# Class keys of eight items in one sixteen-row product, class values made once and spread through DRAM

## The edit

Class values of all 16 items are made by one product into 16 partitions (`cls_v1`, with the column of ones), stored to DRAM, and read back broadcast into `v1[:, :, 1]` on 128 partitions. The product of the class rows takes its class keys from `cls_v1` with 16 rows at once per group: two small VectorE multiplications lay each row's own weight into its item's column (`x_own`), and a transpose turns that into the stationary operand `xec`. The patch values' addition of the bias is half as wide.

```diff
             x_top = pst.sb("x_top", [ROWS, 2])
             xe = pst.sb("xe", [ROWS, 2, N])
             xet = pst.sb("xet", [128, 2, PADDED])
-            xec = pst.sb("xec", [1, 2, PADDED])
+            x_own = pst.sb("x_own", [ROWS, 2, ITEMS])
+            xec = pst.sb("xec", [ITEMS, 2, ROWS])
+            cls_v1 = pst.sb("cls_v1", [ITEMS, H, W])
             xm = pst.sb("xm", [ROWS, 2, H, W])
             x_den = pst.sb("x_den", [ROWS, 2])
             x_inv = pst.sb("x_inv", [ROWS, 2])
...
             xh_ps = x_bank[0:HALF, 2 * H * W:2 * H * W + 2 * ITEMS].rearrange("p (m b) -> p m b", m=2)
             xo_ps = x_bank[0:HALF, 2 * H * W + 2 * ITEMS:2 * H * W + 4 * ITEMS].rearrange("p (m b) -> p m b", m=2)
             xet_ps = t_bank[:, 0:2 * ROWS].rearrange("p (g i h) -> p g i h", g=2, i=GROUP)
-            xec_ps = t_bank[0:1, 2 * ROWS:4 * ROWS].rearrange("p (g i h) -> p g i h", g=2, i=GROUP)
+            xec_ps = t_bank[0:ITEMS, 2 * ROWS:4 * ROWS].rearrange("p (g r) -> p g r", g=2)
+            cls_v_ps = t_bank[0:ITEMS, 0:D]
+            xn_items = xn[:].rearrange("p j (b n) -> p j b n", n=N)
             projected = pst.sem("projected")
             q_copied = pst.sem("q_copied")
             k_copied = pst.sem("k_copied")
...
             xh_done = pst.sem("xh_done")
             xheads_ready = pst.sem("xheads_ready")
             xo_done = pst.sem("xo_done")
+            cls_v_done = pst.sem("cls_v_done")
+            cls_v_ready = pst.sem("cls_v_ready")
+            cls_v_stored = pst.sem("cls_v_stored")
+            cls_v_spread = pst.sem("cls_v_spread")
+            x_own_ready = pst.sem("x_own_ready")
 
             with pst.block() as block:
+                @block.sync
+                def _(sp):
+                    sp.wait_ge(cls_v_ready, 1)
+                    sp.dma_start(dram["collab_cls"], cls_v1[:].rearrange("p h d -> p (h d)")).then_inc(cls_v_stored, 16)
+                    sp.wait_ge(cls_v_stored, 16)
+                    sp.dma_start(v1[:, :, 1].rearrange("p b h d -> p b (h d)"),
+                                 dram["collab_cls"].unsqueeze(0).broadcast_to([128, ITEMS, H * W])).then_inc(
+                                     cls_v_spread, 16)
+                    sp.wait_ge(cls_v_spread, 16)
+
                 @block.gpsimd
                 def _(pool):
                     pool.memset(qx[:], 0.0).then_inc(zeroed, 1)
...
                     pool.memset(q_all[HALF:R[0], 0, :], 1.0).then_inc(zeroed, 1)
                     pool.wait_ge(zeroed, 2)
                     pool.memset(xet[:], 0.0).then_inc(zeroed, 1)
-                    pool.memset(xec[:], 0.0).then_inc(zeroed, 1)
-                    pool.memset(v1[:, :, :, :, HEAD:], 1.0).then_inc(zeroed, 1)
+                    pool.memset(x_own[:], 0.0).then_inc(zeroed, 1)
+                    pool.memset(v1[:, :, 0, :, HEAD:], 1.0).then_inc(zeroed, 1)
                     pool.wait_ge(loaded, LOADED)
                     pool.wait_ge(zeroed, 5)
                     pool.wait_ge(k_copied, 2)
...
                 @block.tensor
                 def _(pe):
                     pe.wait_ge(loaded, LOADED)
+                    for j in range(2):
+                        mm = pe.matmul(cls_v_ps, xn_items[:, j, :, 0], w_v[:, j, :], start=(j == 0), stop=(j == 1))
+                    mm.then_inc(cls_v_done, 1)
                     for t in range(TILES):
                         tokens = slice(t * TILE, (t + 1) * TILE)
                         if t:
...
                         if b >= 2:
                             pe.wait_ge(v_ready, b - 1)
                         for j in range(2):
-                            pe.matmul(v_ps[:, b % 2, 0:D], xn[:, j, patches(b)], w_v[:, j, :],
-                                      start=(j == 0), stop=(j == 1))
-                        for j in range(2):
-                            mm = pe.matmul(v_ps[:, b % 2, D:2 * D], xn[:, j, b * N:b * N + 1].broadcast_to([HALF, 128]),
-                                           w_v[:, j, :], start=(j == 0), stop=(j == 1))
+                            mm = pe.matmul(v_ps[:, b % 2, 0:D], xn[:, j, patches(b)], w_v[:, j, :],
+                                           start=(j == 0), stop=(j == 1))
                         mm.then_inc(v_done, 1)
 
                     for b in range(4):
...
                     for b in range(4, 10):
                         values(b)
                     pe.wait_ge(xe_ready, 1)
+                    pe.wait_ge(cls_v_ready, 1)
                     for g in range(2):
                         pe.transpose(xet_ps[:, g].rearrange("p i h -> p (i h)"), xe[:, g, 1:N], ident[0:ROWS, 0:ROWS])
-                        mm = pe.transpose(xec_ps[:, g].rearrange("p i h -> p (i h)"), xe[:, g, 0:1],
-                                          ident[0:ROWS, 0:ROWS])
+                    pe.wait_ge(x_own_ready, 2)
+                    for g in range(2):
+                        mm = pe.transpose(xec_ps[:, g], x_own[:, g], ident[0:ROWS, 0:ROWS])
                     mm.then_inc(xet_done, 1)
                     for b in range(10, ITEMS):
                         values(b)
...
                             rows = slice(i * ROWS, (i + 1) * ROWS)
                             pe.matmul(out, xet[:, g, rows], v1[:, b, 0].rearrange("p h d -> p (h d)"),
                                       start=(i == 0), stop=False)
-                            mm = pe.matmul(out, xec[0:1, g, rows], v1[0:1, b, 1].rearrange("p h d -> p (h d)"),
-                                           start=False, stop=(i == GROUP - 1))
+                        mm = pe.matmul(out, xec[:, g], cls_v1[:].rearrange("p h d -> p (h d)"), start=False, stop=True)
                     mm.then_inc(xav_done, 1)
                     pe.wait_ge(xa_ready, 2)
                     for g in range(2):
...
                     act.wait_ge(zeroed, 4)
                     act.wait_ge(xet_done, 1)
                     act.activation(own(xet[:]), xet_ps, ACT.Copy).then_inc(xet_ready, 1)
-                    act.activation(own(xec[:]), xec_ps, ACT.Copy).then_inc(xet_ready, 1)
+                    act.activation(xec[:], xec_ps, ACT.Copy).then_inc(xet_ready, 1)
                     act.wait_ge(xh_done, 1)
                     act.activation(xheads[:], xh_ps, ACT.Copy).then_inc(xheads_ready, 1)
 
...
                 def _(dve):
                     def take_values(b):
                         dve.wait_ge(v_done, b + 1)
-                        dve.tensor_tensor(v1[:, b, :, :, 0:HEAD],
-                                          v_ps[:, b % 2, 0:2 * D].rearrange("p (c h d) -> p c h d", c=2, h=H),
-                                          v_bias[:].rearrange("p (h d) -> p h d", h=H).unsqueeze(1).broadcast_to(
-                                              [128, 2, H, HEAD]), ALU.add).then_inc(v_ready, 1)
-
+                        dve.tensor_tensor(v1[:, b, 0, :, 0:HEAD],
+                                          v_ps[:, b % 2, 0:D].rearrange("p (h d) -> p h d", h=H),
+                                          v_bias[:].rearrange("p (h d) -> p h d", h=H), ALU.add).then_inc(v_ready, 1)
+
+                    dve.memset(cls_v1[:], 1.0).then_inc(cls_v_done, 1)
+                    dve.wait_ge(cls_v_done, 2)
+                    dve.tensor_tensor(cls_v1[:, :, 0:HEAD], cls_v_ps.rearrange("p (h d) -> p h d", h=H),
+                                      v_bias[0:ITEMS].rearrange("p (h d) -> p h d", h=H),
+                                      ALU.add).then_inc(cls_v_ready, 1)
                     for t in range(TILES):
                         dve.wait_ge(projected, t + 1)
                         for m in range(2):
...
                     dve.wait_ge(x_top_ready, 1)
                     dve.tensor_tensor(xe[:], xs_ps, x_top[:].unsqueeze(2).broadcast_to([ROWS, 2, N]),
                                       ALU.subtract).then_inc(x_shifted, 1)
-                    for b in range(4, ITEMS):
+                    for b in range(4, 8):
+                        take_values(b)
+                    dve.wait_ge(xe_ready, 1)
+                    for g in range(2):
+                        dve.tensor_scalar(x_own[:, g, g * GROUP:(g + 1) * GROUP], cls_sum[:], xe[:, g, 0:1], None,
+                                          ALU.mult).then_inc(x_own_ready, 1)
+                    for b in range(8, ITEMS):
                         take_values(b)
                     dve.wait_ge(xav_done, 1)
                     dve.tensor_tensor(xm[:], xav_ps, cls_mask[:].unsqueeze(1).unsqueeze(3).broadcast_to([ROWS, 2, H, W]),
...
     for name, experts, k in ROUTED:
         dram[name + "_xs"] = nc.dram_tensor(name + "_xs", (slots_of(experts, k) * BLK, ROW), F32, kind="Internal").ap()
         dram[name + "_z"] = nc.dram_tensor(name + "_z", (k * T, D), F32, kind="Internal").ap()
+    dram["collab_cls"] = nc.dram_tensor("collab_cls", (ITEMS, 12 * 17), F32, kind="Internal").ap()
     dram["mamba_c"] = nc.dram_tensor("mamba_c", (2, STATES, MT), F32, kind="Internal").ap()
```

## What the kernel has to compute

```python
q_shared = x @ Wq.T
k = x @ Wk.T
v = (x @ Wv.T + bv).reshape(B, N, H, Dh).transpose(0, 2, 1, 3)      # H = 12, Dh = 16
q = jnp.einsum('bnd,hd->bhnd', q_shared, Wmix)
scores = jnp.einsum('bhnd,bmd->bhnm', q, k)
content_bias = jnp.einsum('bmd,hd->bhm', x, Wcb)
attn = jax.nn.softmax((scores + content_bias[:, :, None, :]) * SCALE, axis=-1)
out = jnp.einsum('bhnm,bhmd->bhnd', attn, v)
out = out.transpose(0, 2, 1, 3).reshape(B, N, C)
return out @ Wproj.T + bproj
```

## Baseline

| | before |
|---|---|
| median of 3 runs | 2514.97 us |
| the profiled execution | 2514.3 us |
| its span | 2512.1 us |
| PE (TensorE) busy | 2072.5 us (83%) |
| DVE (VectorE) busy | 1450.2 us (58%) |
| ACT (ScalarE) busy | 1034.4 us (41%) |
| POOL (GpSimd) busy | 1173.6 us (47%) |
| patch-key products of the class rows (L3238) | 32 passes, 13.9 us |
| class-key products of the class rows (L3240) | 32 passes, 14.1 us |
| class-value products (L3207) | 64 passes, 13.0 us |

### Profiler output for the unedited kernel

One profiled execution on the slowest core, in us unless ns is written; L12 is line 12 of the kernel. 1 busy time (PEld: TensorE's weight loads), 2 busy tenths in 40 slices (PEclk: granted clock), 3 DMA queues, 4 the chain that ended last, 5 costly groups with the idle time before them and its releaser, 6 DMA issues. The chain is left out here.

```text
span 2512.1 us, 31265 instructions
## 1 busy us (share of the span) xinstructions
PE 2072.5 (83%) x9966; PEld 1483.5 (59%) x9966; DVE 1450.2 (58%) x2416; ACT 1034.4 (41%) x2286; POOL 1173.6 (47%) x942
## 2 busy tenths in 40 slices
PE   7797519947899999999987669889996999926996
PEld 5576317736555655655544548745674667726995
DVE  6466404443899999999997554631244246541222
ACT  3213103316788888888873343321221023311221
POOL 1200364542789899898896241050143045333221
PEclk9696659966899999999999567789895989957997
DMA  7003123342111111111110000320122000061112
GB/s 281 12 1 85 39 83 93 109 127 64 34 50 37 52 51 42 45 51 52 44 42 18 27 12 1 77 63 1 50 66 64 1 1 1 1 182 58 37 38 84
DMA packets 74219, 136.64 MB, mean 54 GB/s; under 512 B 13697, under 2 KB 61008, under 8 KB 69133
## 3 DMA queue, kind: packets, MB, share of 16 engines
q1 hardware_dynamic: 59982, 109.12, 14.6%
q0 software_dynamic: 14080, 25.53, 3.0%
HBM read 91.36 MB, written 46.28 MB: 55 GB/s over the span
## 5 line engine op out<-in xcount | busy, mean ns | idle before, releaser
L1983 POOL TENSOR_TENSOR mamba_seen<-mamba_state,mamba_c_all 128x774 f32<-128x774 f32 x256 | 440.6, 1740 | 85.1 <-DVE mamba_state L2280 81.5
L2280 DVE TENSOR_TENSOR_SCAN mamba_state<-mamba_decay,mamba_inject_ps 128x774 f32<-128x774 f32 x256 | 450.0, 1758 | 1.9 <-ACT mamba_decay L2189 1.9
L2063 PE MATMUL mamba_y_ps<-mamba_seen,bimamba_ident 128*128 128x387 f32 x1024 | 376.0, 489 | 1.7 <-POOL mamba_seen L1983 1.5
L2189 ACT ACTIVATE mamba_decay<-mamba_dt,mamba_A 128x256 f32<-128x256 f32 x768 | 329.6, 499 | 10.6 <-DVE mamba_state L2280 9.0
L2266 DVE TENSOR_TENSOR mamba_inject_ps<-mamba_dtu,mamba_b_ps 128x774 f32<-128x774 f32 x256 | 248.0, 969 | 22.6 <-PE mamba_b_ps L2049 13.4
L2063 PEld LDWEIGHTS mamba_y_ps<-mamba_seen,bimamba_ident 128*128 128x128 f32 x1024 | 176.4, 192 | 86.5 <-POOL mamba_seen L1983 4.0
L3114 POOL TENSOR_TENSOR collab_keys<-collab_k_all,collab_mixing 108x1548 f32<-108x1548 f32 (+1 forms) x32 | 89.8, 2826 | 140.0 <-POOLq L67 81.5
L1523 POOL DMA_INDIRECT geluexp_z<-geluexp_mlp_sent_rows,geluexp_mlp_rows x40 | 52.6, 1316 | 151.2 <-DVE geluexp_mlp_sent_rows L1620 143.1
L2049 PE MATMUL mamba_b_ps<-mamba_parts,bimamba_sel 128*128 128x258 bf16 x256 | 72.0, 281 | 61.8 <-DVE mamba_inject_ps L2266 58.3
L1548 PE MATMUL geluexp_mlp_hid_ps<-geluexp_mlp_xt,geluexp_mlp_held 96*128 96x128 f32 x960 | 115.5, 277 | 0.0
L1294 POOL DMA_INDIRECT grouped_z<-grouped_mlp_sent_rows,grouped_mlp_rows x80 | 77.8, 972 | 79.1 <-DVE grouped_mlp_sent_rows L1420 59.6
(11 more groups left out here) (744 smaller groups left out, 4708.8 us busy)
## 6 DMA issues: line engine op xcount, KB each, us to landing
mamba_c_all<-mamba_c SPq DMA_DIRECT2D x32, 1032.0 KB, 5.5
grouped_xs<-embed_empty SPq DMA_DIRECT2D x1, 7760.0 KB, 27.5
grouped_mlp_rows<-grouped_xs SPq DMA_DIRECT2D x20, 388.0 KB
grouped_x_tok<-grouped_z SPq DMA_DIRECT2D x16, 384.0 KB, 6.0
geluexp_up<-in_geluexp_up SPq DMA_DIRECT2D x1, 4608.0 KB, 26.2
geluexp_down<-in_geluexp_down SPq DMA_DIRECT2D x1, 4608.0 KB, 37.2
shared_xs<-embed_empty SPq DMA_DIRECT2D x1, 3880.0 KB, 34.7
geluexp_xs<-embed_empty SPq DMA_DIRECT2D x1, 3880.0 KB, 41.2
```

The lines of the kernel that those rows point to most:

```text
L1983: pool.tensor_tensor(seen[:, s % SEEN_BUFS].rearrange("p (c n) -> p c n", c=IC), state[:, s % STATE_BUFS].rearrange("p (c n) -> p c n", c=IC),
L2063: mm = pe.matmul(y_ps[:, i, 0:PART], ident[:], seen[:, s % SEEN_BUFS, i * PART:(i + 1) * PART], start=False, stop=(n == STATES - 1))
L2189: ins = act.activation(decay[:, buf, c, :, a:b], by_item(dt[:, t % 2])[:, c, :, a:b], ACT.Exp, scale=A[:, back(t), c, n:n + 1])
L2280: dve.tensor_tensor_scan(flat[0], flat[1], flat[2], 0.0, ALU.mult, ALU.add).then_inc(sem["scanned"], 1)
```

## Measured

The kernel takes 2484.86 us (median of 4 runs, 2480.68 to 2493.67) against 2515.35 us before (4 runs, 2514.25 to 2518.3).

A forecast was written before the change was run, and what follows sets the result against it. TensorE alone was taken to set the pace where the change acts. Values 8.6 us plus class-row product 12.9 us, or 16.5 us and 1 to 3 us behind, save 21.5 or about 27 us: 2491.5 us, range 2486 to 2498 us.

The forecast's parts named there:

- the old pace of 0.52 us a pair: Class-row product: nine pairs of passes ran at 2.4 GHz in 4.65 us before; at 1.2 GHz 0.92 us each.
- a saving of 12.9 or 16.5 us: Class-row product, 18 pairs instead of 32: 12.9 us less if the clock falls, 16.5 us if it holds; about equally likely.
- a clock that falls as before: Class-row product: nine pairs at either clock level remain, 12.9 us go, 2493.5 us in all; about equally likely as holding.
- one that holds: Class-row product: all 18 pairs take 9.3 us, 16.5 us go, 2488 us in all; about equally likely as falling.
- 10.4 us of class-value products gone: Values stretch: sixteen class-value products of 0.65 us each removed from TensorE's path.
- 1.3 us back for the one product: Start of the stage, clock still 1.2 GHz: one class-value product for all items, taken as twice 0.65 us.
- 0.5 us of slips: Values stretch: VectorE's halved copies slip where score work and two new multiplications interrupt them, 0.5 us.
- 1 to 3 us more if the clock held: Small products behind the class-row product: they gain 1 to 3 us more if the clock holds.
- The way to a slower kernel: Spread through DRAM: 2048 short rows land some 65 us after issue, block's end waits, near 2520 us; slower 0.02.
- the forecast for a clock that holds: Whole kernel if the clock holds in the class-row product: about 27 us saved, 2488 us; about equally likely as falling.

The follow-up runs named there:

- one row throughout: Kernel before with every pass of the class-row product cut to one row and the exponent's scale made 1e-6: product 20.57 us, run 2516.4 us.

## Review

### Why the prediction was right and wrong

The direction and most of the size were right; the range of 2486 to 2498 us missed the 2484.86 us by 1.1 us. The main cause of the outcome is the product of the class rows with the values: it fell from 25.88 to 6.99 us, 18.9 us of the 27.0 us that the block gave. With that product's new form alone, and the values made as before, it took 6.99 us as well, and the kernel 2495.84 us against 2515.92 us.

- **The class-row product, mis-sized.** This is the step that failed. The prediction counted 18 pairs of passes instead of 32 and kept the old pace of 0.52 us a pair, with even chances that the clock would fall as before: a saving of 12.9 or 16.5 us. It measured 18.9 us, at 0.39 us a pair. The old pace was itself made by what the change removed. The 18.9 us are three parts. Padding the one-row class product to 64 rows, with passes and gaps as before, kept the clock at 2.4 GHz and took 16.56 us: 9.3 us were the clock. Padding it to 128 rows took the gaps away too and took 11.32 us: 5.2 us were 31 changes between a one-row and a 128-row product, each of which holds back the next weight load. From 11.32 to 6.99 us, 4.3 us: 4.8 us for the 28 passes that are gone, less 0.5 us for the three changes that the new form has. So the count of passes, the visible saving, gave no more than the changes did, and half of what the clock gave.
- **The gaps.** With the same passes in the same order, 0.27 us of idle time stands ahead of each weight load where 128-row and 64-row (or one-row) products alternate, and none where both have 128 rows. The Trainium skill's TensorEngine Tiling (Array Packing), section Key Properties, says that a change of the tiling mode drains TensorE. The gaps fit that, if passes of 64 rows or fewer run in another mode than those of 128; no row of the traces names the mode. The traces also bound it: the class scores alternate 108 and 96 rows, and 64 such passes ran in 7.1 us, 0.11 us each, with weight loads that left no idle time.
- **The clock.** The prediction gave even chances to a clock that falls as before and one that holds; it held. In the four kernels without a one-row pass in this product it held to the end of the product, in the four with them it fell inside it: 4.65 us after the start in the kernel before, 7.9 us with the old class keys' product put back, 11.5 us with each group's class products behind its patch products, and 1.6 us with one row throughout. In the last of these TensorE had no gap, and with 64-row and 128-row passes alternating it had all the gaps of before and kept 2.4 GHz. So the gaps alone do not bring the fall; passes with one row do, without gaps. The Trainium skill's TensorE: Matmul & The Clock Gate, section What's actually happening, says that a monitor sets the ratio from how busy the engine has been. The gapless one-row stream at a granted 0.50 for 18.9 us differs from that, if busy means issuing, and the measurement decides. When exactly the clock falls stays open: sixteen one-row passes in a row, 2.9 us of them, ran at 2.4 GHz where the class products stood behind the patch products, there is one trace of each kernel, and the kernel with one row throughout had other weights too.
- **The values.** Forecast: 10.4 us of class-value products gone, 1.3 us back for the one product, 0.5 us of slips, 8.6 us net. Measured: the values stretch lost 9.36 us, so the slips were 1.0 us. Over half of them is one wait of 0.56 us: VectorE was still preparing the class queries when TensorE wanted the first item's buffer back for the third item. The start of the block grew by 2.5 us: 1.36 us of that was the product itself, as forecast. The other 1.14 us is the first tile of queries and keys, 8.09 us instead of 6.95 us, since the clock rose 6.4 us into that tile and not 4.2 us; the prediction had no term for it. Net 6.9 us instead of 8.6 us; the values change alone, with the class keys entering as before, took 2509.08 us against 2515.92 us.
- **What follows the product.** Forecast: 1 to 3 us more if the clock held. Measured: 1.2 us, and little behind it: the clock fell to 1.2 GHz some 0.4 us after the main loop began, so its first twelve score passes took 5.83 us against 6.10 us.
- **The spread through DRAM.** Forecast: at most 17 us, started about 50 us before the block ends, and hidden. Measured: 7.5 us, started 65.6 us before it, and hidden. The way to a slower kernel, a transfer that lands some 65 us after its issue, did not come up.
- **The sum.** -6.9 - 18.9 - 1.2 = -27.0 us, which from 2514.97 us is 2488.0 us, inside the range and equal to the forecast for a clock that holds. That is luck in part: in that case the class-row product gave 2.4 us more than forecast, the values 1.7 us less, and what follows some 0.8 us less. The block's sum misses the measured 2484.86 us by 3.1 us. Of these, 2.0 us lie outside the block in the two traces, in unchanged code (3.1 us less ahead of it, 1.1 us more behind it), and 1.1 us between the traces and the medians of the runs. Over the traces of the eight kernels, which share all code outside the block, the block began between 1930.2 and 1935.9 us, and the time from the start of the main loop to the end of the span varied from 481.9 to 488.2 us. The range had no term for that spread.

### What to carry to other kernels

Before costing removed products at their old pace, look at the idle time of the weight loads between them: where products of few rows alternate with products of many, the pace belongs to the alternation, and grouping by row count or padding with zero rows gives most of the gain in the product with as many passes as before (11.9 and 11.3 us instead of 25.9 us here). Read the granted clock of the same stretch separately: a stream of one-row products can lose half of it with no gap at all. Where each item needs a one-row product of its own, put the items into one operand with one row each, as the kernel after does (36 passes instead of 64, 6.99 us).

### What the runs showed of the hardware

- A change between a 128-row and a 64-row product costs about 0.17 us at 2.4 GHz (16.56 against 11.32 us, with 31 changes), and the pace is the same with one row in place of 64 (0.26 us a pass); between 108 and 96 rows no idle time shows.
- One-row passes alone run at nearly the same pace as 128-row passes, 0.17 us each at 2.4 GHz, but 18.9 us of them without a gap ran at 1.2 GHz, while 16.6 us of passes with 64 and 128 rows, with a gap at each change, ran at 2.4 GHz.
- A zero-padded operand keeps the clock: 127 of the 128 weight rows of half of the passes held zeros, and the granted clock was 1.00 for 11.3 us.
